# Graph layer 0 of a fused network: the order of VectorE's activation splits, and W2's upper parts on ScalarE

**Trace summary.** The page is one execution under the profiler, slowest core; times in us unless marked ns, Lnnn a source line. Parts: engine busy times, 40 slices in busy tenths (PEclk is TensorE's granted clock), DMA queues, the critical chain, the costliest instruction groups (busy, mean ns, idle before and its releaser), DMA issues. The chain is left out here.

```text
span 2959.6 us, 117784 instructions
## 1 busy us (share of the span) xinstructions
PE 2674.2 (90%) x44608; PEld 2439.2 (82%) x44608; DVE 2071.1 (70%) x6141; ACT 1901.5 (64%) x5006; POOL 1612.1 (54%) x2677
## 2 busy tenths in 40 slices
PE   7999999978888888868888889999999999999957
PEld 5777777777777777758888888999999999999956
DVE  6887888744444444457777777777777788888868
ACT  4666666644444444447777777787787678888824
POOL 6777777600000000046666665666666678888844
PEclk9999999999999999979999999999999999999979
DMA  3111111000000000020000001100000000000002
GB/s 97 36 36 36 36 37 43 13 11 13 12 13 13 12 13 13 12 81 22 23 21 25 21 21 36 51 9 9 9 9 9 28 31 9 9 9 9 8 22 92
DMA packets 110837, 74.60 MB, mean 25 GB/s; under 512 B 51504, under 2 KB 109360, under 8 KB 110512
## 3 DMA queue, kind: packets, MB, share of 16 engines
q1 hardware_dynamic: 96800, 61.03, 7.1%
q10 hardware_dynamic: 13968, 12.72, 1.5%
HBM read 51.68 MB, written 22.02 MB: 25 GB/s over the span
## 5 line engine op out<-in xcount | busy, mean ns | idle before, releaser
L1613 PE MATMUL g_H<-g_hT_upper,g_w_upper 128*128 128x256 f32 x1536 | 465.9, 303 | 5.6 <-DVE g_hT_rest L1357 5.5
L1641 PE MATMUL g_F<-g_w_upper,g_act_upper 128*128 128x256 f32 x1408 | 406.4, 289 | 60.2 <-DVE g_act_rest L1390 60.2
L1613 PE MATMUL g_H<-g_hT_rest,g_w_upper 128*128 128x256 f32 x1536 | 437.1, 285 | 0.0
L1613 PE MATMUL g_H<-g_hT_upper,g_w_rest 128*128 128x256 f32 x1536 | 437.0, 284 | 0.0
L1189 ACT ACTIVATE g_act_raw<-g_H,g_small 128x256 f32<-128x256 f32 x768 | 319.0, 470 | 143.2 <-PE g_H L1613 142.0
L1641 PE MATMUL g_F<-g_w_upper,g_act_rest 128*128 128x256 f32 x1408 | 396.3, 281 | 0.0
L1641 PE MATMUL g_F<-g_w_rest,g_act_upper 128*128 128x256 f32 x1408 | 396.3, 281 | 0.0
L762 POOL COPY l_xt<-seq 128x64 f32 x256 | 60.5, 236 | 599.0 <-PE l_O L773 595.3
L1641 PEld LDWEIGHTS g_F<-g_w_upper,g_act_upper 128*128 128x128 f32 x1408 | 265.9, 189 | 71.5 <-DVE g_act_rest L1390 71.2
L330 ACT ACTIVATE a_probs<-a_S,a_nmax 128x256 f32<-128x256 f32 x512 | 236.3, 479 | 118.4 <-DVE a_nmax L424 85.3
L1613 PEld LDWEIGHTS g_H<-g_hT_upper,g_w_upper 128*128 128x128 f32 x1536 | 297.0, 193 | 13.4 <-issue 9.3
(11 more groups left out here) (224 smaller groups left out, 8410.7 us busy)
## 6 DMA issues: line engine op xcount, KB each, us to landing
gmask<-masks ACTq DMA_DIRECT2D x97, 128.0 KB, 2.0
x<-in_x_dram SPq DMA_DIRECT2D x32, 256.0 KB, 3.0
a_adj<-in_adj_dram SPq DMA_DIRECT2D x32, 256.0 KB, 2.7
hidden<-l_hs SPq DMA_DIRECT2D x512, 16.0 KB, 1.4
seq<-hidden SPq DMA_DIRECT2D x32, 256.0 KB, 2.7
out_dram<-q_res SPq DMA_DIRECT2D x32, 256.0 KB, 2.1
masks<-gmask SPq DMA_DIRECT2D x32, 128.0 KB, 1.7
g_w_raw<-in_L_gnn_W_dram SPq DMA_DIRECT2D x6, 512.0 KB, 3.9
```

The lines of the kernel that those rows point to most:

```text
L1613: last = pe.matmul(hidden_bank[m // 2][:, m % 2 * N:(m % 2 + 1) * N], w[:, c, m * P:(m + 1) * P], x[:, c, :], start=(c == 0 and k == 0), s ...
L1641: last = pe.matmul(ff_bank[:, it * D:(it + 1) * D], x[:, m, it * P:(it + 1) * P], w[:, m, :], start=(m == 0 and it == 0 and k == 0), stop= ...
```

**Old kernel.**

| | before |
|---|---|
| time, median of 3 (lowest to highest) | 2969.48 us (2964.39 to 2971.04) |
| the profiled execution: its time, span | 2961.34 us, 2959.6 us |
| granted TensorE clock, mean | 0.98 |
| busy share PE / DVE / ACT / POOL | 90% / 70% / 64% / 54% |
| graph network, layer 0 | about 1310 to 1815 us of the span |

**Task.**

```python
mask = adjacency_matrix.astype(jnp.float32) + jnp.eye(n) > 0
x = node_features                                   # layernorm of the LSTM's result, (32, 256, 256)
for l in range(3):
    si = x @ attn_w[l, :d]
    sj = x @ attn_w[l, d:]
    scores = si[:, :, None] + sj[:, None, :] + attn_b[l]
    scores = jnp.where(scores >= 0, scores, 0.2 * scores)
    scores = jnp.where(mask, scores, -jnp.inf)
    attn = jax.nn.softmax(scores, axis=-1)
    agg = jnp.einsum('bij,bjd->bid', attn, x)
    h = layernorm(x + agg, g1[l], beta1[l])
    ff = jax.nn.gelu(h @ W1[l] + b1[l], approximate=False) @ W2[l] + b2[l]   # 256 -> 1024 -> 256
    x = layernorm(h + ff, g2[l], beta2[l])
```

**Change tried.**

- Layer 0 has bank 2's upper part copied on ScalarE as well; VectorE keeps only the subtraction.
- VectorE's four products of the entering graph are cut in two pairs: two ahead of the third bank's split, two behind it. The score parts (`as_neighbour`) move behind the fourth bank's split, and the first products for the next layer (`next_pair(..., 0)`) behind `split_hT` while graphs enter.
- The upper parts of W2 are copied on ScalarE, not VectorE: the first half at the end of the body before a layer, the second in the layer's first body. VectorE's `split_w2(.., 0)` moves to the end of the body before.
- In the start-up graph 2 is normalised and multiplied earlier on GpSimd, ScalarE and VectorE.

```diff
-        ON_ACT = ((1, 3), (1, 3), (3,))
+        ON_ACT = ((1, 2, 3), (1, 3), (3,))
         FIRST = (1, 0, 0)
...
+        def w2_part(l, half):
+            return slice(max(half * MC // 2, 2 * FIRST[l]), (half + 1) * MC // 2)
...
+                def w2_uppers(l, half):
+                    act.wait_ge((w2_half_in, net_in)[half], (l + 1) * 16)
+                    part = w2_part(l, half)
+                    act.activation(w2_upper[:, part, :], w2_raw[:, part, :], ACT.Copy).then_inc(w2_upper_done, 1)
...
@@ ScalarE, body @@
                         norm_extra(B + gone - 1, gone - 1)
+                    if isinstance(now[1], int) and now[1] == 0:
+                        w2_uppers(now[0], 1)
                     feed(*now, range(2, NB))
...
                     if soon:
                         attend(*soon)
+                    if crossing:
+                        w2_uppers(ahead[0], 0)
@@ VectorE @@
                 def split_w2(l, half):
 
-                    dve.wait_ge((w2_half_in, net_in)[half], (l + 1) * 16)
-                    part = slice(max(half * MC // 2, 2 * FIRST[l]), (half + 1) * MC // 2)
-                    dve.tensor_copy(w2_upper[:, part, :], w2_raw[:, part, :]).then_inc(w2_upper_done, 1)
                     dve.wait_ge(w2_upper_done, 2 * l + half + 1)
+                    part = w2_part(l, half)
...
-                def pair_entered(e):
+                def pair_entered(e, s):
                     dve.wait_ge(extra_nodes, e + 1)
-                    pairs(e, aw_first, 0)
-                    pairs(e, aw_first, 1).then_inc(extra_done, 1)
+                    last = pairs(e, aw_first, s)
+                    if s == 1:
+                        last.then_inc(extra_done, 1)
...
@@ VectorE, body @@
-                    if first:
-                        split_w2(l, 0)
                     if FIRST[l] == 0:
                         split_act(l, b, range(0, 1))
...
                     split_act(l, b, range(1, 2))
+                    entered = later and later[0] == 0
+                    if entered:
+                        pair_entered(later[1], 0)
                     if first:
                         split_w2(l, 1)
                     split_act(l, b, range(2, 3))
-                    if later and later[0] == 0:
-                        pair_entered(later[1])
-                    if later:
+                    if entered:
+                        pair_entered(later[1], 1)
+                    if later and not entered:
                         as_neighbour(*later)
                     split_act(l, b, range(3, NB))
+                    if entered:
+                        as_neighbour(*later)
...
-                    if pairing and not crossing:
+                    if pairing and not crossing and not entered:
                         next_pair(*past, 0)
                     if ahead:
                         split_hT(*ahead)
                     if crossing:
                         split_w1(ahead[0], 1)
                         shift_bias(ahead[0])
+                    if crossing or entered:
                         if pairing:
                             next_pair(*past, 0)
                     if pairing:
                         next_pair(*past, 1)
+                    if crossing:
+                        split_w2(ahead[0], 0)
```

More of the change, by code:

```diff
@@ L1111, in start @@
                 def start(later, soon, at):
-                    for e in range(2):
+                    for e in range(3):
                         enter(e)
                         rsqrt_extra(e)
-                    enter(2)
+                    enter(3)
                     rsqrt1(*at)
-                    rsqrt_extra(2)
-                    enter(3)
                     rsqrt_extra(3)
@@ L1247, in start @@
                     w1_uppers(0, 0)
+                    norm_extra(2, 2)
                     w1_uppers(0, 1)
@@ L1252, in start @@
                     warm_up(*soon)
-                    norm_extra(2, 2)
                     hT_out(*at)
                     attend(*soon)
+                    w2_uppers(0, 0)
                 def body(later, soon, ahead, now, behind, past):
@@ L1460, in start @@
                     dve.wait_ge(aw_first_in, 2 * 16)
-                    pair_entered(0)
+                    pair_entered(0, 0)
+                    pair_entered(0, 1)
                     as_neighbour(*at)
@@ L1465, in start @@
                     reciprocals(*at)
+                    moments_extra(2, 2)
                     turned(*at)
-                    pair_entered(1)
+                    pair_entered(1, 0)
+                    pair_entered(1, 1)
                     as_neighbour(*soon)
@@ L1470, in start @@
                     aggregated(*at)
-                    moments_extra(2, 2)
+                    pair_entered(2, 0)
+                    pair_entered(2, 1)
                     largest(*soon)
+                    as_neighbour(*later)
                     split_w1(0, 1)
-                    moments_extra(3, 3)
                     shift_bias(0)
                     split_hT(*at)
-                    pair_entered(2)
-                    as_neighbour(*later)
+                    moments_extra(3, 3)
+                    split_w2(0, 0)
                 def body(later, soon, ahead, now, behind, past):
```

**Outcome.** The kernel now needs 1.6% less time.

| | before | after |
|---|---|---|
| time, median of 4 (lowest to highest) | 2966.93 us (2961.69 to 2971.04) | 2916.19 us (2914.66 to 2920.33) |
| ratio | 1 | 0.9839, 95% interval 0.9828 to 0.9851 |
| span of the profiled execution | 2959.6 us | 2912.9 us |
| busy share PE / DVE / ACT / POOL | 90 / 70 / 64 / 54% | 92 / 71 / 66 / 55% |

The kernel became 50.7 us faster by the medians, and 46.7 us between the two profiled executions. Both lie on the forecast's side; the forecast was 32 us.

The account below looks back on a forecast made before the run. The prediction took TensorE as the pacing engine of layer 0, not kept fed because of VectorE's split of the last activation bank. 1.1 us a graph times 29 graphs gave 32 us: 2969.5 - 32 = 2937 us, range 2916 to 2957.

Parts of the forecast that it names:

- TensorE waits for the fourth split: Layer 0, each graph: VectorE's split of the last activation bank ends TensorE's wait, which falls from 1.89 to about 0.5 us.
- the 1.35 us forecast: Layer 0, one graph: VectorE's split of the last activation bank was to start at about 1580.1, 1.35 us earlier.
- ScalarE pays for the copy of bank 2's upper part in time it has: Layer 0: VectorE loses its 0.43 us cast; ScalarE pays 0.64 us for such a copy, in time it has.
- putting the score parts behind the fourth split is worth 0.3 us: Layer 0, VectorE: the score parts, 0.3 us, no longer run ahead of the last activation bank's split.
- moving the next layer's first products behind the turned-activation split gives back 0.25 us: Layer 0, VectorE: feed-forward addition and turned-probability copy come about 1 us later against TensorE, a new wait of about 0.25 us.
- The sum, 1.1 us a body times 29 bodies: Layer 0: 1.1 us left a graph after the new wait, times 29 graphs, 32 us in all.
- The crossings between layers, zero give or take 3: Between layers: W2's upper parts hold ScalarE a few microseconds behind a transfer; counted as zero, give or take 3 us.

**Why the gain was forecast, and why it was larger by more than half.**

The main cause of the measured 50.7 us (from 2966.9 to 2916.2 us) is the order of VectorE's work in each body of layer 0. The body, which is the work for one graph, shortened from 17.70 to 16.47 us, and about 1.08 us of this are the order's. With the body alone changed (start and W2 as before) the kernel took 2924.9 us against 2965.0 of the kernel before, 40 of about 48 us (0.9839 of 2965.0 is 2917.3). With VectorE's order alone put back into the changed kernel it took 2946.1 us, some 29 us more than the changed kernel, and the body 17.55 us. The forecast had 32 us, and its range began at 2916 us: the measured time lies at its very edge.

**That TensorE waits for the fourth split (VectorE's subtraction for the last activation bank), and that this wait shrinks: right.** It was put at about 0.5 us and came out at 0.83, from 1.89. Two products at 0.42 us each did run ahead of the third split, in time in which VectorE waited for ScalarE; what this is worth by itself wasn't measured. The fourth split started about 1.5 us earlier against TensorE's first product behind the aggregation, a little more than the 1.35 us forecast. But it took 0.5 us longer, 1.20 us where it was 0.69, which more than accounts for the missing 0.3 us: earlier in the body it starts beside GpSimd's additions (1572.04 to about 1573.6), behind which it ran before. The Trainium skill, page "SBUF — State Buffer", section "SBUF: two separate sides", says that of a VectorE operation with two SBUF inputs and a GpSimd operation that reads SBUF the one that starts first has their shared port pair for its whole instruction, and the other is blocked; the trace agrees, with the same split at 1.20 us beside GpSimd and at 0.69 us clear of it.

**That ScalarE pays for the copy of bank 2's upper part in time it has, and that its removal from VectorE helps: half right.** ScalarE had the time. But with the copy put back on VectorE the kernel lost nothing: 2915.3 us, 0.9831 of the kernel before, against 0.9839 for the change whole. It falls into VectorE's wait, 0.46 us of which is left. In the old order the copy's move was worth 0.15 us a body, by difference.

**That putting the score parts behind the fourth split is worth 0.3 us: wrong in effect.** With the parts ahead of the fourth split again TensorE waited 1.1 us there instead of 0.8, and the kernel took 2914.5 us, no more than with the change whole. The 0.3 us came back on TensorE between the scores and the first product behind the aggregation, 7.26 us where the changed kernel took 7.56.

**That moving the next layer's first products behind the turned-activation split gives back 0.25 us: this step failed.** The forecast looked only at what comes later through the move, and that delay stayed small: TensorE's step into the aggregation was 0.20 us where matmuls otherwise followed each other by 0.12. It missed what comes earlier: with TensorE's wait for the fourth split shortened, the turned-activation split would have ended last, and the products stood ahead of it. With that one move undone, TensorE waited 0.8 us in every body for that split, the body was 17.21 us instead of 16.47, and the kernel took 2932.7 us. With the rest of the change in place the move is 0.74 us gained, not 0.25 lost. In the trace of before this stood as a wait of 0.29 us: with 1.9 us of waiting for the fourth split ahead of it the second wait was 0.3 us, with 0.8 us ahead of it 0.8 us.

**The sum, 1.1 us a body times 29 bodies: near, by errors that cancel.** Too much was counted for the fourth split (1.35 us; its wait fell by 1.06) and the sign of the term above was wrong; the body came to 1.24 us. That the 32 us of this term landed so close to the 31 us that the 25 bodies brought is luck. Along TensorE the 1.24 us are 1.00 us from the first product behind the aggregation to the fourth bank and 0.35 us from the scores to the aggregation, where the second wait had stood, less 0.11 us in the aggregation itself.

**What the sum left out.** Six bodies of the kernel before each had a stretch of about 3 us at half the granted clock, 5.9 us in all, gone after. The start, zero in the sum: graph 2 enters earlier, and the kernel with start and W2 put back was 4 us longer from graph 0 to graph 3. The crossings between layers, zero give or take 3: 2.5 and 1.9 us in the traces; with W2's upper parts put back on VectorE the time was the same within its interval (2918.7 us, ratio 0.9839), so what of it is W2's isn't shown in the times. These make up most of the difference between 32 and 50.7 us.

**Open.** Why the clock fell in the kernel before. It fell after a pause of 1.9 us in one body of about four, but the pause was 1.9 us in the others too (1.87 to 1.90 us), so its length alone doesn't tell which body is hit. With the old order but the copy on ScalarE, and start and W2 changed, the pauses were 1.7 us, TensorE's busy time nearly the same (88.8 against 88.2%), and the clock never fell in that layer, so the new order isn't needed for these 5.9 us. Nor is the copy's move: with the new order and the copy back on VectorE the clock didn't fall either. Whether the 0.16 us of pause or the body's other spacing makes the difference wasn't tried.

**What to carry to other kernels.**

When a producer is late for the bounding engine, look for the work that stands ahead of it and has room elsewhere: work in the producer's own idle time cost nothing here, though it made that engine busier, while taking work off the engine at a place where it waits anyway gained nothing. List the waits in a body in order, small ones too: once the largest is cut, the next one in the cycle can take over at a higher price (0.8 us here, from 0.3), and a move that looks like a side effect may be the one that pays. Judge a step by the length of the body, not by the wait that it shortens: here one wait went from 1.1 to 0.8 us and the body stayed as it was.

**What the runs showed of the hardware.**

- A 128x512 subtraction on VectorE with both inputs in SBUF took 0.69 us clear of GpSimd's two-input operations and 1.20 us beside them; a 128x256 product 0.42 and 0.97 us. Here the split moved 1.5 us earlier and lost 0.5 us of that by starting beside the additions.
- TensorE's granted clock fell to 0.50 for about 3 us in six of 25 bodies, all of which had a pause of 1.9 us, and in none of 25 with pauses of up to 1.7 us, at nearly the same busy share. The price was 1 us a time, in a kernel whose mean clock reads 0.98.
